# Four graph layers on one core: the last layer's adjacency product in double steps, and the max pass's edge-weight product on 128 rows

## The edit

Two edits. In the last layer a step takes two source blocks (`TWOS` = 25 steps a pair, the last with one block). The gate is laid out as half i, destination n, block of the step j, so that ScalarE writes each of its two sigmoids with a stride of two f32 (8 bytes), and VectorE multiplies 512 elements in one instruction, the counts of two neighbouring blocks being neighbours in memory. TensorE's stationary operands are read with that stride. The weights have three places of 512 instead of four of 256, in `dlT`, `dlLT` and `idxT`, and the gates have all of `scaled`, four places of 512. The fixed places between the steps are halved.

In the max pass, c9 and w9 have 128 rows of which only nine are not zero. c9 is zeroed at the start, w9 once when the table has been written out, behind VectorE's additions of the bias to x. SP's row loads wait for it.

```diff
-STEPS = PAIRS * BLOCKS
-AT_PREP, AT_ATT, AT_SPLIT, AT_FOLD, AT_AGG = 28, 36, (2, 6), (16, 20), (20, 24)
+TWOS = -(-BLOCKS // 2)
+IN_TWO = [min(2, BLOCKS - 2 * h) for h in range(TWOS)]
+AT_PREP, AT_ATT, AT_SPLIT, AT_FOLD, AT_AGG = 14, 18, (1, 3), (8, 10), (10, 12)
-        c9 = sb("c9", [9, D], bf16)
+        c9 = sb("c9", [P, D], bf16)
-        gate = scaled[:, 0:2, :].rearrange("p a n -> p (a n)").rearrange("p (b k n) -> p b k n", b=4, k=2)
-        weight = scaled[:, 2:4, :].rearrange("p a n -> p (a n)").rearrange("p (b k n) -> p b k n", b=4, k=2)
+        gate = scaled[:, :, :].rearrange("p b (i n k) -> p b i n k", i=2, k=2)
+        weight = [t.rearrange("p (i n k) -> p i n k", i=2, k=2) for t in (dlT[:, 0:4 * P], dlLT[:, 0:4 * P], idxT[:, 0:4 * P].bitcast(fp32))]
...
             sp.wait_ge(tab_written, 16 * CHUNKS * (L2 + 1))
+            sp.wait_ge(rest_zeroed, 1)
...
+            dve.memset(c9[:, :], 0.0)
             dve.wait_ge(ld_first, 16)
...
             link(last)
+            dve.wait_ge(tab_written, 16 * CHUNKS * (L2 + 1))
+            dve.memset(w9[:, :, :], 0.0).then_inc(rest_zeroed, 1)
             transposed_one_hots(0, 0)
...
-                        if t >= 4:
-                            dve.wait_ge(pair_done, t - 3)
-                        dve.tensor_tensor(weight[:, t % 4], gate[:, t % 4], c_blk[:, 2 * q % ABUF:2 * q % ABUF + 2, :, k], ALU.mult).then_inc(weighted, 1)
+                        if t >= 3:
+                            dve.wait_ge(pair_done, t - 2)
+                        n = IN_TWO[k]
+                        dve.tensor_tensor(weight[t % 3][:, :, :, 0:n], gate[:, t % 4, :, :, 0:n], c_blk[:, 2 * q % ABUF:2 * q % ABUF + 2, :, 2 * k:2 * k + n],
+                                          ALU.mult).then_inc(weighted, 1)
...
-                        act.activation(gate[:, t % 4].rearrange("p k n -> p (k n)"), ps_adv(q), ACT.Sigmoid, bias=att[:, k, 0:1]).then_inc(gate_ready, 1)
+                        for j in range(IN_TWO[k]):
+                            last = act.activation(gate[:, t % 4, :, :, j], ps_adv(q).rearrange("p (i n) -> p i n", i=2), ACT.Sigmoid,
+                                                  bias=att[:, 2 * k + j, 0:1])
+                        last.then_inc(gate_ready, 1)
...
-                        last = pe.matmul(to, c9[:, :], w9[0:9, q, cut], start=False, stop=True)
+                        last = pe.matmul(to, c9[:, :], w9[:, q, cut], start=False, stop=True)
...
-                        for i, u in enumerate((2 * q, 2 * q + 1)):
-                            last = pe.matmul(ps_rows(u), weight[:, t % 4, i, 0:VB_COLS[u]], rows_view(3)[:, k, :], start=(k == 0), stop=(k == BLOCKS - 1))
+                        for j in range(IN_TWO[k]):
+                            for i, u in enumerate((2 * q, 2 * q + 1)):
+                                last = pe.matmul(ps_rows(u), weight[t % 3][:, i, 0:VB_COLS[u], j], rows_view(3)[:, 2 * k + j, :],
+                                                 start=(k == 0 and j == 0), stop=(2 * k + j == BLOCKS - 1))
                         last.then_inc(pair_done, 1)
```

More of the change, by code:

```diff
@@ L262, in gnn @@
         c_moved = sem("c_moved")
+        rest_zeroed = sem("rest_zeroed")
         zeroed = sem("zeroed")
@@ L521, in _ @@
                     if q >= 2:
-                        sp.wait_ge(weighted, BLOCKS * (q - 1))
+                        sp.wait_ge(weighted, TWOS * (q - 1))
                     sp.dma_start(c_blk[:, u % ABUF, 0:VB_COLS[u]].rearrange("p (g r) k -> p g (r k)", r=STRIP), A_d[:, u * SPB:u * SPB + k, :]).then_inc(c_in[u % ABUF], 16)
@@ L1073, in split @@
                 w = VB_COLS[u]
-                dve.wait_ge(pair_done, BLOCKS * (u // 2 + 1))
+                dve.wait_ge(pair_done, TWOS * (u // 2 + 1))
                 if u >= 4:
@@ L1088, in _ @@
             for q in range(PAIRS + 1):
-                for k in range(BLOCKS if q < PAIRS else AT_SPLIT[1] + 1):
+                for k in range(TWOS if q < PAIRS else AT_SPLIT[1] + 1):
                     if q < PAIRS:
-                        t = q * BLOCKS + k
+                        t = q * TWOS + k
                         if k == 0:
@@ L1329, in _ @@
             for q in range(PAIRS + 1):
-                for k in range(BLOCKS if q < PAIRS else AT_AGG[1] + 1):
+                for k in range(TWOS if q < PAIRS else AT_AGG[1] + 1):
                     if q < PAIRS:
-                        t = q * BLOCKS + k
+                        t = q * TWOS + k
                         if k == 0:
@@ L1676, in att_of @@
                 if q >= 2:
-                    pe.wait_ge(gate_ready, BLOCKS * (q - 1))
+                    pe.wait_ge(gate_ready, TWOS * (q - 1))
                 for k, u in enumerate((2 * q, 2 * q + 1)):
@@ L1697, in _ @@
             for q in range(PAIRS + 1):
-                for k in range(BLOCKS if q < PAIRS else AT_FOLD[1] + 1):
+                for k in range(TWOS if q < PAIRS else AT_FOLD[1] + 1):
                     if q < PAIRS:
-                        t = q * BLOCKS + k
+                        t = q * TWOS + k
                         if k == 0 and q >= 2:
```

## The computation

```python
# third layer (L2): a message for every edge, maximum over the edges of a destination
msg_in = jnp.concatenate([h[src], h[dst], w[:, None]], axis=1)
msg = jax.nn.relu(msg_in @ W1 + b1) @ W2 + b2
agg = jax.ops.segment_max(msg, dst, num_segments=n)
agg = jnp.where((deg > 0)[:, None], agg, 0)
return jax.nn.relu(jnp.concatenate([h, agg], axis=1) @ U1 + c1) @ U2 + c2

# fourth layer (L3): gated sum over the edges, then a GRU cell and a batch norm
att = jax.nn.sigmoid(xs @ W_att[:d] + xd @ W_att[d:] + b_att)   # xs = x[src], xd = x[dst]
messages = (xs @ W_msg + b_msg) * att
aggregated = jax.ops.segment_sum(messages, dst, num_segments=num_nodes)
```

## Where the time went without the edit

| | us |
|---|---|
| median of 3 runs (6252.43 to 6262.61) | 6258.78 |
| profiled execution, its own time | 6265.11 |
| its span in the profile | 6263.0 |
| busy in the span: PE / DVE / ACT / POOL | 5341.8 / 4168.9 / 2853.5 / 1747.1 |
| max pass (first GpSimd gather to last) | 3928.7 to 5199.6 |
| last layer, multiplies of counts and gates | 5299.4 to 6162.9 |
| mean granted clock of TensorE, of its full speed | 0.948 |

### One profiled run, no edit

How to read it: one execution, slowest core, us unless ns; L and a number is a source line. 1 busy time by engine, 2 the same in 40 slices (tenths; PEclk the granted TensorE clock), 3 DMA queues, 4 the chain that set the end, 5 groups by cost and what they waited for, 6 DMA issues and landing times.

```text
span 6263.0 us, 124636 instructions
## 1 busy us (share of the span) xinstructions
PE 5341.8 (85%) x30743; PEld 3765.3 (60%) x30744; DVE 4168.9 (67%) x12241; ACT 2853.5 (46%) x7039; POOL 1747.1 (28%) x1720
## 2 busy tenths in 40 slices
PE   3677777899999998788888887898999888898988
PEld 2333333788888887444444444666666666777775
DVE  4999999443343334566666667555555556999996
ACT  3566666111111112677677776322222224666664
POOL 1000000000000000566666664666666661000001
PEclk7999999999999999898989887999999999999999
DMA  3333333555555553211111111322222232222220
GB/s 90 106 127 128 128 128 127 198 188 184 179 189 175 210 198 103 56 46 45 45 45 46 45 45 43 92 86 88 87 87 88 87 88 66 106 85 106 85 100 21
DMA packets 395944, 649.07 MB, mean 104 GB/s; under 512 B 99831, under 2 KB 338386, under 8 KB 370639
## 3 DMA queue, kind: packets, MB, share of 16 engines
q1 hardware_dynamic: 330844, 526.22, 25.0%
q0 software_dynamic: 54832, 117.48, 6.9%
q10 hardware_dynamic: 10052, 2.53, 0.2%
HBM read 511.57 MB, written 134.42 MB: 103 GB/s over the span
## 4 chain that ended last, share of the span: by engine, by line
PE 71%; issue 10%; DVE 9%; ACT 5%; ACTq 2%; another core or an unknown queue 1%; DVEq 1%; DMA 1%; POOL 1%; SPq 0%; POOLq 0%
PE ps L1514 19%; PE ps L1570 11%; PE ps L1705 6%; PE ps L1498 5%; PE ps L1624 5%; PE ps L1633 4%; DVE scaled L1099 4%; PE ps L1640 3%; PE ps L1495 3%; PE ps L1626 2%; ACT scaled L1199 2%; PE ps L1627 2%; PE ps L1569 2%; PE ps L1412 2%; PE ps L1647 1%
## 5 line engine op out<-in xcount | busy, mean ns | idle before, releaser
L548 POOL DMA_INDIRECT rg<-tab_L,idxT x1664 | 1658.7, 997 | 3323.7 <-DMA tab_L<-planes 2438.8
L1514 PE MATMUL ps<-planes 128*128 128x384 bf16 (+1 forms) x7350 | 1225.0, 327 | 15.0 <-DVE planes L839 11.6
L1514 PEld LDWEIGHTS ps<-planes 128*128 128x128 f16 (+1 forms) x7350 | 1036.8, 142 | 167.3 <-issue 17.6
L1256 ACT ACTIVATE scaled<-onehot,rg 128x128 f32<-128x128 f32 x2912 | 892.3, 388 | 388.1 <-PE ps L1570 190.6
L1570 PE MATMUL ps<-scaled,rg 128*128 128x512 f32 x1664 | 1020.6, 706 | 0.0
L1705 PE MATMUL ps<-planes,scaled 128*128 128x128 f32 (+1 forms) x4900 | 757.1, 298 | 89.6 <-DVE scaled L1099 89.4
L1569 PEld LDWEIGHTS ps<-rg,onehot 128*128 128x128 f32 x1664 | 337.3, 212 | 745.0 <-issue 390.0
L1099 DVE TENSOR_TENSOR scaled<-scaled,planes 128x256 f32<-128x256 f32 x1225 | 776.7, 716 | 10.5 <-DMA planes<-A_d 7.6
L1199 ACT ACTIVATE scaled<-ps 128x392 f16 x1184 | 588.5, 497 | 411.3 <-PE ps L1498 314.3
L1705 PEld LDWEIGHTS ps<-planes,scaled 128*128 128x128 f32 (+1 forms) x4900 | 628.5, 190 | 209.6 <-DVE scaled L1099 104.6
L826 DVE TENSOR_SCALAR rg<-onehot,planes 128x392 f16<-128x392 f16 x2368 | 723.7, 306 | 0.0
(11 more groups left out here) (256 smaller groups left out, 6239.7 us busy)
## 6 DMA issues: line engine op xcount, KB each, us to landing
planes<-A_d SPq DMA_DIRECT2D x196, 1568.0 KB, 8.2
A_d<-scaled SPq DMA_DIRECT2D x1184, 98.0 KB, 1.7
planes<-rows_d SPq DMA_DIRECT2D x209, 256.0 KB
rg<-tab_L,idxT POOLq DMA_INDIRECT x1664
real_row<-real_d SPq DMA_DIRECT2D x200, 32.0 KB, 4.0
planes<-w_d SPq DMA_DIRECT2D x209, 9.0 KB
tab_L<-planes SPq DMA_DIRECT2D x7, 476.0 KB, 3.1
x_keep<-planes SPq DMA_DIRECT2D x7, 448.0 KB, 3.0
```

The source lines that it names most:

```text
L548: pool.indirect_dma_start(ring[:, q * GROUP + g, 0:width], None, table[:, :], bass.IndirectOffsetOnAxis(idxT[:, at:at + 1], 0)).then_inc(g ...
L1256: last = act.activation(scaled[:, s % 4, m * P:(m + 1) * P], onehot[:, q % 2, g, :], ACT.Copy, scale=ring[:, s, D + m:D + m + 1])
L1514: last = pe.matmul(ps_agg(u), a_blk[n % ABUF][:, 0:w, k], q_rows[l % 2][:, k].rearrange("p t n -> p (t n)"), start=(k == 0), stop=(k == BL ...
```

## A guess before measuring

VectorE bounds the last layer, TensorE's instruction stream the max pass. Median 6258.8 less 219 us (last-layer pairs from 34.5 to 25.8 us) plus 5 us at the max pass's start makes 6045 us; range 5930 to 6215.

## On the chip

Run time went down by 2.7%.

The changed kernel takes 6083.9 us (median of 4 runs, 6082.0 to 6086.6), against 6255.6 us for the kernel before in the same comparison (4 runs). The ratio is 0.973, 95% interval 0.9718 to 0.9741: 172 us saved, where 214 were forecast (6045 us): 168 of them in the last layer, and the forecast had 219 there. The time lies within the range. The profiled execution has a span of 6079.9 us.

The account below looks back on a forecast made before the run.

Parts of the forecast that it names:

- The bound moves from VectorE to TensorE: Last layer: VectorE falls to 19.7 us a pair; TensorE, at 23.6 us before stalls, becomes the bound.
- The multiply: Last layer, VectorE: a multiply of 512 takes 720 ns, period 0.65 us; bounds 686 to 1266 ns.
- Sigmoid's steps: Last layer, ScalarE: writing in steps of 8 bytes costs nothing; upper bound 0.29 us a sigmoid, 35.7 us a pair.
- Weight load "nothing": Last layer, TensorE: reading weights in 8-byte steps adds nothing to 0.112 us a record; upper bound 42 ns, 32.0 us a pair.
- Stalls of 2.2: Last layer, TensorE idle a pair: 0.7 and 0.75 behind splits, up to 0.4 preparation, 0.3 ScalarE, 0.1 waits; together 2.2 us.
- Max pass gives nothing: Max pass: the 128-row product could free 1.18 us a quad, 245 us in all, but was given nothing.
- TensorE's own instruction stream: Max pass: TensorE's register loads, block addresses and 76 loads and products are late, shown by 0.9 us of "issue" a quad.
- Rival 1: Max pass: drains from changing the tiling mode bound it after all; 5870 us, with half of that 5955; chance 0.13.
- Start of the pass: Max pass start: memset of w9 1.7, issue 0.4 and row landing 3 lose 5 us, 3 to 8.
- Rivals 2, 3, 4: Last-layer: 2, steps cost partly, 6115 to 6225, 0.14; 3, weight load doubles, 6518, 0.07; 4, no change, 6255 to 6275, 0.06.

Follow-up runs that it names:

- the static addresses: Max-pass products always read block 0, without TensorE's register loads and block addresses, against the changed kernel and the same with the 9-row product: 6125.2 and 6119.7 us.

## Afterwards

### Why the prediction was right, and where it wasn't

**The bound moves from VectorE to TensorE: right.** VectorE 34.29 of 34.50 busy before, 22.8 of 27.6 after.

**The multiply: right in kind, too low.** 808 ns for 720 forecast, above the 690 to 760 named there. It costs little, since with a period of 0.72 (the distance of two multiplies that wait for nothing) it stays under TensorE's 0.94 for a double step.

**Sigmoid's steps: nearly nothing.** The line's median went from 473 to 500 ns, but consecutive ones overlap, and ScalarE is busy with its sigmoids for 491 us of the layer where it was for 569. Whether the 27 ns are the step in its output wasn't tried alone.

**Weight load "nothing": mis-sized.** A record every 0.118 us in place of 0.112, measured both ways. 196 x 0.006 = 1.2 us a pair, 29 us in all, of a price between my bounds of 0 and 42 ns. In an engine that sets the pace, 5% of a record counts 196 times. The sum had this term at nothing for a reason that didn't hold (half as many places touched); it is the largest part of what the pair missed.

**Stalls of 2.2: right in place, 2.5 in size.** Forecast 0.7 and 0.75 behind the splits, up to 0.4 at the preparation, 0.3 from ScalarE; measured 0.84, 0.79, 0.68 and 0.22. The sum by my steps is then 23.1 (records) + 1.7 (attention products and folds: 0.89 and two of 0.40) + 2.5 = 27.3 of 27.6 us, and with the waits counted from start to start (2.8) the whole 27.6. With 25.8 forecast (1.2 too little for the loads, the rest for the stalls), 25 pairs make 45 of the 50 us by which the layer's 695 missed its 645.

**Max pass gives nothing: right by luck, since the reason was wrong.** The earlier trace rows were read rightly: what absorbs 2 us of more work returns nothing for less. But the step from there to "TensorE's own instruction stream" was an inference from idle time called "issue", and the static addresses refute it. GpSimd's cycle of four gathers and the wait for a late update sets the quad. Rival 1 had the right pieces: the drain is real (0.24 us a slot, 1.0 a quad) and GpSimd is the next bound. It took GpSimd's floor for 5.2 us a quad, gathers and issue only, and left out the 1.2 us of "remote" that stood in the same row, 75.8 us of 400. Four gathers of 1.01, three times 0.31 between them and these 1.2 are 6.1, so GpSimd is at the quad's time already and rival 1 has nothing to give.

**Start of the pass: about right, and immeasurable.** The mask comes 5.4 us behind the last bias addition (3938.02, the end of L641's record) where it came 0.04 behind it before, of them 0.91 memset and 4.20 waiting for rows; the max pass alone has a ratio of 0.9997, at most 1.0007 (4 us lost), so at least a part of these 5.4 us never reaches the kernel's time or comes back later in the pass.

**Rivals 2, 3, 4.** Multiplies of 808, sigmoids of 500 and loads of 196 ns end them; no step costs what VectorE pays for single counts at 98 bytes.

### What to carry to other kernels

When a bound moves to a new engine, price every term of that engine to a few nanoseconds: an access step that costs 5% of an instruction is invisible on the engine that waits and costs its full amount on the one that doesn't. Idle time called "issue" names no cause; before it is put down to an instruction stream, look at what the other engines wait for in the same period, and take a wait for "remote" on three engines at once as a clue. More buffers give lead only where nothing else in the loop uses it up: with five in place of three a pair lost 0.3 us, with the splits moved as well 1.8. Place the rare long work behind the point where the lead has built up.

### What was unexpected in the hardware

- In the max pass with three or four gathers a quad TensorE's semaphore updates stand 0.9 to 4.6 us (medians) behind its records, while the updates of the last layer are 0.01 us behind. With 3 or 4 gathers a quad none of 680 and 488 falls inside a gather record; with 2 a quad they are prompt. Cause open.
- The distance of a quad differs between chips with the same max pass, 6.04 and 6.16 us; 208 quads make 25 us of the 43 to 48 by which the times of the kernel before differ between these chips. It isn't the gathers that differ (0.94 and 1.2 us on both) but the wait from the last gather to the update: 0.97 us on the one, 1.09 on the others (medians).
- From 3960 to 4800 us TensorE's mean granted clock was 0.95 to 0.96 in the three kernels with the 9-row product and four gathers, and 0.97 to 1.00 in those with 128 rows. The quad doesn't follow it: 6.153 us at 0.95 and 6.154 at 0.97 on one chip.
- A multiply of 512 elements of which one operand comes in pairs costs 808 ns and one of 256 with a count at a time 711: twice the work for 14% more.
- VectorE pays 284 ns where its output of 512 f32 alternates between two places 512 bytes apart; TensorE pays 4 ns a load for reading 128 f32 at a step of 8 bytes.
